# Two expert stages of a fused two-layer network: picks, gather statistics and the counting of equal picks rewritten

## The diff under test

Three parts of `experts` change. The picks run on 128 partitions (64 experts by two halves of the images). One comparison of all positions with all lanes, eight multiplications and one sum replace the 64 steps. Thirteen loads replace seven, and eight small stores replace four. The gathers report on four semaphores, one per quarter of the images, and VectorE takes each quarter's statistics, root (an integer guess and three rounds) and weighting when that quarter has landed. In the last part a matmul with a broadcast index column replaces widening and transposition, ScalarE weights the parts, and the count of earlier equal picks is one more column of the matmuls that sum the parts, with four matmuls of that one column more per image.

```diff
-                for q in range(64):
-                    v.scalar_tensor_tensor(hit[:, :, :], posf[:, :, :], float(q), cand_f[:, :, q:q + 1].broadcast_to([64, nb, 8]),
-                                           ALU.is_equal, ALU.mult).then_inc(gstat, 1)
...
-                    v.tensor_tensor(tok[:, :, :], tok[:, :, :], hit[:, :, :], ALU.add).then_inc(gstat, 1)
+                done(v.tensor_tensor(hit[:, :, :], posf[:, :].rearrange("p (n a) -> p n a", a=1).broadcast_to([128, 8 * NH, 64]),
+                                     lane[:, :].rearrange("p (a q) -> p a q", a=1).broadcast_to([128, 8 * NH, 64]), ALU.is_equal))
+                for b in range(NH):
+                    at_b = hit[:, 8 * b:8 * b + 8, :]
+                    last = v.tensor_tensor(at_b, at_b, cand_f[:, b:b + 1, :].broadcast_to([128, 8, 64]), ALU.mult)
+                done(last)
+                done(v.tensor_reduce(tok[:, :, :].rearrange("p b e -> p (b e)"), hit[:, :, :], AX.X, ALU.add))
...
-                        .then_inc(gathered, 16)
-                pool.wait_ge(gathered, 16 * NG)
...
-                gp.tensor_tensor(w[:, 4, :], w[:, 0, :], half[:, :], ALU.pow).then_inc(gdev, 1)
...
+                        .then_inc(gathered[n // PER], 16)
...
+                for m in range(GROUPS):
+                    of = slice(PER * m, PER * m + PER)
+                    stat, y = bn[:, of, :], rs[:, of]
+                    dve.wait_ge(gathered[m], 16 * PER)
+                    for t in range(PER * m, PER * m + PER):
+                        last = v.bn_stats(bn[:, t, :], G[:, t, wide_row])
+                    done(last)
...
+                    done(v.tensor_scalar(bits[:, :], w[:, 4, of].bitcast(U32), 1, None, ALU.logical_shift_right))
...
+                    for _ in range(ROUNDS):
+                        done(v.scalar_tensor_tensor(w[:, 0, of], w[:, 4, of], -0.5, y, ALU.mult, ALU.mult))
+                        done(v.tensor_tensor(w[:, 1, of], w[:, 0, of], y, ALU.mult))
+                        done(v.scalar_tensor_tensor(y, w[:, 1, of], 1.5, y, ALU.add, ALU.mult))
+                    done(v.tensor_tensor(y, y, wt[:, of], ALU.mult))
+                    for t in range(PER * m, PER * m + PER):
+                        v.tensor_scalar(XW[:, t, :], G[:, t, wide_row], mean[:, t:t + 1], rs[:, t:t + 1],
+                                        ALU.subtract, ALU.mult).then_inc(weighted, 1)
...
-                            last = nc.tensor.transpose(ps[:, b % 2, 128 * q:128 * q + 128], wide[:, b % 2, q, :], k.ident[:, :])
+                            n = 4 * b + q
+                            last = nc.tensor.matmul(ps[:, b % 2, 128 * q:128 * q + 128], at_f[:, n:n + 1].broadcast_to([128, 128]),
+                                                    k.ident[:, :], start=True, stop=True)
...
+                            alone = lambda start: nc.tensor.matmul(out[:, 128:129], earlier[:, b % 2, q, :], part[:, b % 2, 0, 128:129],
+                                                                   start=start, stop=start, skip_group_check=True)
...
+                                cols = 129 if r < q else 128
+                                last = nc.tensor.matmul(out[:, 0:cols], same[:, b % 2, 512 * r + 128 * q:512 * r + 128 * q + 128],
+                                                        part[:, b % 2, r, 0:cols], start=r == 0, stop=r == 3, skip_group_check=True)
...
+            @block.scalar
...
+                            last = nc.scalar.activation(part[:, b % 2, q, 0:128], O2[:, b, :], ACT.Copy, scale=wt[:, n:n + 1])
...
-                            v.tensor_scalar(part[:, b % 2, q, :], O2[:, b, :], wt[:, n:n + 1], None, ALU.mult)
-                            v.scalar_tensor_tensor(seen[:, q, :], row, at_f[:, n:n + 1], earlier[:, q, :], ALU.is_equal, ALU.mult,
-                                                   accum_out=count[:, n:n + 1])
-                            last = v.tensor_scalar(same[:, b % 2, q, :], row, at_f[:, n:n + 1], None, ALU.is_equal)
+                            last = v.tensor_scalar(same[:, b % 2, 512 * q:512 * q + 512], ps[:, b % 2, :], at_f[:, n:n + 1], None,
+                                                   ALU.is_equal)
...
+                        v.tensor_tensor(earlier[:, b % 2, :, :], same[:, b % 2, :].rearrange("p (q k) -> p q k", k=640)[:, :, 0:128],
+                                        before[:, :].rearrange("p (a c) -> p a c", a=1).broadcast_to([128, 4, 128]), ALU.mult)
```

More of the change, by code:

```diff
@@ L1022, in sb @@
             return scope.enter_context(nc.sbuf_tensor(tag + name, shape, dt))
[L1024 to L1041, removed]
+        NH, GROUPS = nb // 2, 4
+        PER = NG // GROUPS
+        cand = sb("cand", [128, NH, 64])
+        cand_u = sb("cand_u", [128, NH, 64], U32)
+        cand_f = sb("cand_f", [128, NH, 64])
+        half_top = sb("half_top", [128, 2, NH])
+        group_u = sb("group_u", [128, NH, 64], U32)
+        group_f = sb("group_f", [128, NH, 64])
+        lane_i = sb("lane_i", [128, 64], I32)
+        lane = sb("lane", [128, 64])
+        part_of = sb("part_of", [128, 64])
+        image_at = sb("image_at", [128, NH])
+        hit = sb("hit", [128, 8 * NH, 64])
+        sums = sb("sums", [128, 2, NH])
+        top = sb("top", [128, NH, 8])
+        pos = sb("pos", [128, NH, 8], U32)
+        posf = sb("posf", [128, 8 * NH])
+        tok = sb("tok", [128, NH, 8])
+        d2 = sb("d2", [128, 2, NH])
+        tot = sb("tot", [128, 2, NH])
+        prob = sb("prob", [128, NH, 8])
+        tok2 = sb("tok2", [128, 2, NH, 4])
+        prob2 = sb("prob2", [128, 2, NH, 4])
         at_f = sb("at_f", [128, NG])
@@ L1048, in experts @@
         w = sb("w", [128, 5, NG])
-        half = sb("half", [128, NG])
+        mean = sb("mean", [128, NG])
+        rs = sb("rs", [128, NG])
+        bits = sb("bits", [128, PER], U32)
+        guess = sb("guess", [128, PER])
         sel = sb("sel", [128, 64])
@@ L1056, in experts @@
         ps = scope.enter_context(nc.psum_tensor(tag + "ps", [128, 8, 512], F32))
-        loaded, step, es, packed, gathered, gstat, gdev, pooled = (
-            sem(tag + n) for n in ("loaded", "step", "es", "packed", "gathered", "gstat", "gdev", "pooled"))
+        loaded, step, es, packed, pooled, numbered, rooted, weighted = (
+            sem(tag + n) for n in ("loaded", "step", "es", "packed", "pooled", "numbered", "rooted", "weighted"))
+        gathered = [sem(tag + f"gathered{n}") for n in range(GROUPS)]
         if layer == 0:
@@ L1068, in _ @@
             def _(sp):
[L1069 to L1073, removed]
-                sp.dma_start(b1[:, :], p.weight1[layer][:, C, :]).then_inc(loaded, 16)
@@ L1075, in _ @@
[L1075 to L1080, removed]
+                for ih in range(2):
+                    on, of = slice(64 * ih, 64 * ih + 64), slice(NH * ih, NH * ih + NH)
+                    for hf in range(2):
+                        half = slice(64 * hf, 64 * hf + 64)
+                        sp.dma_start(cand[on, :, 32 * hf:32 * hf + 32], k.best[half, of, :]).then_inc(loaded, 16)
+                        sp.dma_start(cand_u[on, :, 32 * hf:32 * hf + 32], k.best_at[half, of, :]).then_inc(loaded, 16)
+                        sp.dma_start(sums[on, hf, :], k.total[half, of]).then_inc(loaded, 16)
@@ new lines, in _ @@
+                sp.dma_start(b1[:, :], p.weight1[layer][:, C, :]).then_inc(loaded, 16)
+                sp.wait_ge(step, 22)
+                for ih in range(2):
+                    on, of = slice(64 * ih, 64 * ih + 64), slice(4 * NH * ih, 4 * NH * ih + 4 * NH)
+                    for h in range(2):
+                        half = slice(64 * h, 64 * h + 64)
+                        sp.dma_start(at_f[half, of], tok2[on, h, :, :].rearrange("p b q -> p (b q)")).then_inc(packed, 16)
+                        sp.dma_start(wt[half, of], prob2[on, h, :, :].rearrange("p b q -> p (b q)")).then_inc(packed, 16)
@@ L1082, in _ @@
+                sp.wait_ge(packed, 128)
             @block.scalar
             def _(act):
-                act.wait_ge(step, 3)
+                act.wait_ge(step, 2)
                 nc.scalar.activation(d2[:, :, :], d2[:, :, :], ACT.Exp)
                 nc.scalar.activation(prob[:, :, :], prob[:, :, :], ACT.Exp).then_inc(es, 1)
+            @block.gpsimd
+            def _(pool):
+                nc.gpsimd.iota(lane_i[:, :], pattern=[[1, 64]], base=0, channel_multiplier=0).then_inc(numbered, 1)
@@ L1090, in _ @@
                 v = nc.vector
[L1091 to L1105, removed]
+                n = 0
@@ new lines, in done @@
+                def done(made):
+                    nonlocal n
+                    n += 1
+                    made.then_inc(step, 1)
+                    dve.wait_ge(step, n)
+                for s in range(8):
+                    v.memset(part_of[:, 8 * s:8 * s + 8], 32.0 * (s % 4) + 4.0 * (s // 4))
+                for ih in range(2):
+                    for b in range(NH):
```

(173 more changed lines are left out.)

30 lines of the change are left out of this document (removed).

## What the kernel has to compute

```python
probs = softmax(einsum('bsd,ed->bse', _ln_t(t), gate_w) + gate_b, axis=1)
vals, idx = top_k(probs.transpose(0, 2, 1), 8)
topv, flat_idx = vals.transpose(0, 2, 1), idx.transpose(0, 2, 1).reshape(Bn, 8 * E)
gathered = take_along_axis(_ln_t(t), flat_idx[:, :, None], axis=1).reshape(Bn, 8, E, Dn)
pooled = einsum('bked,bke->bed', gathered, topv)
h = gelu(einsum('ebd,edh->ebh', concat(pooled, 1), weight1))
out = einsum('ebh,eho->beo', concat(h, 1), weight2)
weighted = einsum('beo,bke->bkeo', out, topv).reshape(Bn, 8 * E, O)
t = t + zeros(Bn, Sn, O).at[arange(Bn)[:, None], flat_idx].add(weighted)
```

## The kernel as it stood

| | before |
| --- | --- |
| time, median of 3 runs | 9353.16 us (9338.29 to 9358.85) |
| the profiled execution's own time | 9358.66 us |
| its span in the trace | 9357.0 us |
| mean granted TensorE clock | 0.894 of 2.4 GHz |
| stage `experts`, layer 0, first VectorE work to last scatter issued | about 4595 to 5221 us |
| busy share of the span: PE, DVE, ACT, POOL | 82%, 77%, 55%, 67% |

### Profiler output for the unedited kernel

How to read it: one execution, slowest core, us unless ns; L and a number is a source line. 1 busy time by engine, 2 the same in 40 slices (tenths; PEclk the granted TensorE clock), 3 DMA queues, 4 the chain that set the end, 5 groups by cost and what they waited for, 6 DMA issues and landing times. The chain is left out here.

```text
span 9357.0 us, 229420 instructions
## 1 busy us (share of the span) xinstructions
PE 7658.5 (82%) x63295; PEld 6897.5 (74%) x63295; DVE 7191.4 (77%) x21083; ACT 5119.9 (55%) x14354; POOL 6255.4 (67%) x9120
## 2 busy tenths in 40 slices
PE   7999999989899999989457588888888888277666
PEld 6888888888888888889446577777777777156444
DVE  7999999989889888989714688888888888525222
ACT  4666666678888888888400145555555555200222
POOL 5777777768787777878421578787787788312443
PEclk9999999999999999999756899999999999656666
DMA  2112112133333333333123356556565564232999
GB/s 86 72 72 76 72 72 75 64 89 107 98 106 102 98 107 101 104 105 102 51 85 91 118 152 173 148 161 166 144 165 165 146 173 126 56 99 75 365 402 384
DMA packets 1035522, 1204.81 MB, mean 129 GB/s; under 512 B 125968, under 2 KB 849552, under 8 KB 1001744
## 3 DMA queue, kind: packets, MB, share of 16 engines
q1 hardware_dynamic: 677776, 771.03, 27.6%
q10 hardware_dynamic: 307840, 274.24, 10.0%
q0 software_dynamic: 49152, 151.18, 4.2%
HBM read 777.92 MB, written 417.11 MB: 128 GB/s over the span
## 5 line engine op out<-in xcount | busy, mean ns | idle before, releaser
L1714 PE MATMUL ps_conv<-cv_parts,cv_band 128*128 128x127 f16 (+1 forms) x12288 | 1625.9, 232 | 252.2 <-DMA cv_band<-bands 131.2
L1714 PEld LDWEIGHTS ps_conv<-cv_parts,cv_band 128*128 128x128 bf16 x12288 | 1340.4, 149 | 416.0 <-issue 213.1
L1714 PE MATMUL ps_conv<-cv_signs,cv_band 128*128 128x127 f16 (+1 forms) x12288 | 1618.6, 231 | 0.0
L1714 PEld LDWEIGHTS ps_conv<-cv_signs,cv_band 128*128 128x128 f16 x12288 | 1315.6, 149 | 0.0
L1963 POOL TENSOR_TENSOR cv_norm<-cv_x,cv_mean 128x512 f32<-128x512 f32 x512 | 806.2, 1575 | 423.6 <-DVE cv_parts L1902 359.2
L1848 DVE SCALAR_TENSOR_TENSOR cv_x<-ps_conv,unscale,cv_x 128x128 f32<-128x128 f32 x2048 | 798.0, 458 | 336.1 <-PE ps_conv L1714 333.2
L848 PE MATMUL ps_queries<-ctx,qa_qt 128*128 (+1 forms) x4096 | 834.5, 349 | 205.4 <-ACT qa_qt L903 107.9
L848 PEld LDWEIGHTS ps_queries<-ctx,qa_qt 128*128 128x128 f32 x4096 | 682.1, 196 | 309.4 <-issue 145.4
L889 ACT ACTIVATE qa_qp<-qa_qb,qa_bias,qa_sc 128x128 f32<-128x128 f32 x2048 | 842.0, 491 | 1.3 <-POOL qa_bias L983 1.3
L248 PE MATMUL ps_keys<-wk,ka_x 128*128 128x192 f32 x4096 | 841.8, 328 | 0.0
L309 ACT ACTIVATE ka_kp<-ka_kb,ka_bias,ka_sc 128x128 f32<-128x128 f32 x2048 | 841.1, 484 | 0.0
(11 more groups left out here) (296 smaller groups left out, 20664.9 us busy)
## 6 DMA issues: line engine op xcount, KB each, us to landing
cv_band<-bands SPq DMA_DIRECT2D x4096, 38.2 KB, 2.1
x_wide<-qa_x SPq DMA_DIRECT2D x512, 260.0 KB, 3.8
cv_x<-x_wide ACTq DMA_DIRECT2D x256, 520.0 KB, 4.1
ka_x<-in_x SPq DMA_DIRECT2D x128, 1024.0 KB, 4.6
qa_x<-in_x SPq DMA_DIRECT2D x128, 1024.0 KB, 6.7
x_rows<-cv_x ACTq DMA_DIRECT2D x256, 512.0 KB, 4.3
tc_x<-x_rows SPq DMA_DIRECT2D x512, 256.0 KB, 9.0
out<-tc_o POOLq DMA_DIRECT2D x512, 256.0 KB, 6.2
```

Source lines behind the costliest of these rows:

```text
L1714: last = nc.tensor.matmul(out[:, to], weights.bitcast(BF16) if kind == 0 else weights, moving, start=dy == 1 and step == 0, stop=dy == 2 a ...
```

## Timing with the edit

The kernel now needs 2.7% less time.

| | before | after |
| --- | --- | --- |
| time, median of 4 runs each | 9356.01 us | 9107.93 us |
| ratio to before | | 0.9734 (95% interval 0.9717 to 0.9751) |
| the profiled execution's span | 9357.0 us | 9100.4 us |

The kernel is faster by 2.66%, 248 us. The interval of the ratio allows 233 to 265 us. The time lies 12 us under the forecast range and 52 us under the forecast.

What follows compares the result with a forecast made beforehand. The prediction took both expert stages to run alone, nearly one engine at a time outside the expert loop, so savings leave the total. Picks 62, gathers 78 and counting 53 sum to 193 us saved: 9160 us, range 9120 to 9205.

Steps and rivals of the forecast that it cites:

- Picks: Expert picks, first top-8 to index cast: 63.7 us falls to about 30, 2 given back to loads; 62 us over both layers.
- Gathers: Stretch behind the last gather, to pooling's end: 55 us falls to about 16 with quarters; 78 us over both layers.
- Counting: Last part of both expert stages: VectorE sheds work, TensorE goes from 36 to 48 passes; 35 plus 18, 53 us saved.
- The way to slower: VectorE beside gathers and scatters doubles GpSimd's 1.25 us issue, adding some 160 and 35 us, for 9410 us; slower 0.02.

## Afterwards

### Why the forecast of 9160 us was 52 us too high

**Main cause of the gain.** The expert stages run alone, one engine after another, so every microsecond saved on the engine that sets the pace leaves the total. Three parts gave it: the last part (counting equal picks and summing) 100 us, the gathers 80, the picks 57, which is 237 of the measured 248 (interval 233 to 265). With the last part undone alone the kernel took 9232.06 us, with the picks undone alone 9157.97, with the gathers' overlap undone alone 9178.75, against 9108 with all three (0.9854, 0.9798 and 0.9797 of the kernel before, against 0.9734). The other 11 us lie outside the stages, and two traces of the changed kernel reach layer 0's stage 10 us apart.

**Picks: forecast 62 us, measured 57.** The passes were priced rightly: compare, eight multiplications and sum took 4.42, 4.91 and 4.42 us for the forecast 14 together. The preparation took 10.1 us for 9, the tail with the stores 7.6 for 7. A layer's picks fell from 63.4 to 31.6 us. Of that, some 3.4 us per layer were given back to thirteen loads in place of seven; the forecast had 2.

**Gathers: forecast 78 us, measured 80.** The forecast left only the last quarter's statistics, root, weighting and pooling behind the last gather. The tail behind the last gather fell from 55 to 15 us per layer. One group of 64 gathers in place of four brought 30.5 us per layer back, so three quarters of this gain is overlap, and the remaining 9.4 us is the root that left GpSimd.

**Counting: forecast 53 us, measured 100. This is the step that failed.** It made TensorE the limit of the last part in both layers and set two numbers, both too high.
- TensorE's price. The forecast took 0.168 us a pass from layer 0 before, multiplied it by 48 passes, got up to 8 us an image and made TensorE the limit there. For layer 1 it scaled 5.2 us to 6.9. But that price belonged to a TensorE that was granted a mean clock of 0.80 in this stretch, while it waited for VectorE. Both levels stand in the trace of the kernel before: the same 32 passes took 6.32 us in an image where the clock was at 0.50 (1.2 GHz) for most of them, and 3.84 us in the next at 1.00 (2.4 GHz). Changed, it is granted 1.00, and 48 passes take 5.6 (layer 0) and 5.36 us (layer 1) of busy time. That the price moves with what TensorE is given to do, and is no property of the stage, was tried in the kernel before: with the sums run twice, 905 passes in place of 478 cost 0.120 us each in place of 0.163, the granted clock rose from 0.80 to 0.97, and the last part grew by only 2.7 us. The Trainium skill, "TensorE: Matmul & The Clock Gate", section "What's actually happening", says that a gate sets the clock to one of two levels by how busy the engine has been. The rows of this stage agree with it. Busy time alone does not decide here, though: in the expert loop TensorE was busy for 236.74 of 245 us at 0.50, and why, no run here shows.
- VectorE's work. The forecast put "about 7" us an image in layer 0 and gave no sum for it. From 9.82 us an image, the widening (0.78), the parts (0.78), the second comparison (2.7) and some 0.4 of small steps go, and 0.7 for the masked copy comes: 5.9, which is what the timeline shows.

The forecast's own sum does not hold together either: "over 9" us an image (9.3 by its two figures) less its limit of 8 gives some 20 us over sixteen images in layer 0, and not the 35 that it put.

So the limits are VectorE in layer 0 at 5.9 us an image and TensorE in layer 1 at 5.36. With the weighting of the parts put back on VectorE, layer 0's last part grew by 11.6 us and layer 1's by 0.6. Sixteen images at 9.82 less 5.89 and at 8.16 less 5.36 give 63 and 45. The traces show less, 58.7 and 41.4, as the last image saves nothing; 35 and 18 were forecast. These 47 us are nearly the whole miss of 52; the picks (5 us less than forecast), the gathers (2 more) and what lies outside the stages make up the rest.

**The way to slower** had VectorE doubling GpSimd's issue time. Beside the statistics the gathers kept a median of 0.947 us (0.944 before). At the scatters one of four in 14 of the 16 images took up to 1.39 us in layer 0 and 1.34 in layer 1, where most take 0.97; VectorE and TensorE still set the pace.

### What to carry to other kernels

Before a TensorE pass is priced from a trace, look at the granted clock of that very stretch: where it is a mean of two levels, as here beside long waits, a change that fills the waits can make the passes cheaper (0.163 to 0.120 us here). Do not count on it without a trace, as the expert loop of this kernel stayed at 0.50 although TensorE was busy nearly throughout. Where work moves from one engine to another, sum the new rows for both engines, for each stage that uses the code, because the limit can be a different engine in each (here VectorE in one layer and TensorE in the other). A chain of statistics behind a long row of gathers is worth splitting: four groups hid 30.5 of 46 us, since GpSimd's issue of 1.25 us a gather set the pace anyway.

### What the runs showed of the hardware

A scatter's issue on GpSimd took longer where it started during one VectorE operation. GpSimd's timeline in the changed kernel, layer 0:

```profile
5021.30 0.97 POOL L1374 DMA_INDIRECT x_wide<-e_G,e_dest_u  x1 [0.69 <-DVE e_G L1468]
5022.57 0.97 POOL L1374 DMA_INDIRECT x_wide<-e_G,e_dest_u  x1 [0.30 <-issue]
5023.85 1.39 POOL L1374 DMA_INDIRECT x_wide<-e_G,e_dest_u  x1 [0.31 <-issue]
5025.54 0.97 POOL L1374 DMA_INDIRECT x_wide<-e_G,e_dest_u  x1 [0.30 <-issue]
```

The one that starts at 5023.85 meets the product of two SBUF tiles that VectorE began at 5023.70 (0.69 us) and takes 1.39 us in place of 0.97. In layer 1 it is 1.23 in most images, and four scatters with their gaps of 0.30 us then fill the 5.36 us of an image: GpSimd is level with TensorE there. With the weighting of the parts back on VectorE the product begins later in a scatter, in layer 1 as here:

```profile
8381.55 0.97 POOL L1374 DMA_INDIRECT x_rows<-e_G,e_dest_u  x1 [0.30 <-issue]
...
8382.20 0.69 DVE L1470 TENSOR_TENSOR e_earlier<-e_same,e_before 128x512 f32<-128x512 f32 x1
8382.82 0.96 POOL L1374 DMA_INDIRECT x_rows<-e_G,e_dest_u  x1 [0.31 <-issue]
```

The product overlaps the last 0.32 us of one scatter and the first 0.07 us of the next, and none of the three takes longer. The Trainium skill, "SBUF — State Buffer", section "SBUF: two separate sides", says that a VectorE operation with two SBUF inputs and a GpSimd operation that reads SBUF exclude each other at a shared port, and that the first to start holds it for its whole instruction. The 1.39 us fit that; the 0.32 us of overlap without delay do not, if the whole issue counts as such a read. Which access of the scatter was held up, no run here shows.
